# The ranking of layer 1's edges rides on layer 0's first gathers

**Trace summary.** The page is one execution under the profiler, slowest core; times in us unless marked ns, Lnnn a source line. Parts: engine busy times, 40 slices in busy tenths (PEclk is TensorE's granted clock), DMA queues, the critical chain, the costliest instruction groups (busy, mean ns, idle before and its releaser), DMA issues.

```text
span 3183.6 us, 59926 instructions
## 1 busy us (share of the span) xinstructions
PE 2615.5 (82%) x11552; PEld 1171.3 (37%) x11552; DVE 2318.0 (73%) x5186; ACT 1273.2 (40%) x3461; POOL 1956.4 (61%) x2117
## 2 busy tenths in 40 slices
PE   5889999999999999769999766767767666766987
PEld 2124444444444444224544322222222222222443
DVE  6989999999999999545555466666666666664777
ACT  0344444444444444102222244434443444432676
POOL 0237777777777777750000177777777777775664
PEclk9559999999999999759999899899999999975999
DMA  5247777777777777853333488888888888877665
GB/s 188 83 131 204 203 205 204 205 206 205 206 203 207 205 202 207 245 169 91 106 100 99 138 247 249 247 247 249 250 249 247 244 251 250 246 223 176 219 224 187
DMA packets 232876, 638.16 MB, mean 200 GB/s; under 512 B 38024, under 2 KB 38854, under 8 KB 232836
## 3 DMA queue, kind: packets, MB, share of 16 engines
q0 software_dynamic: 144640, 475.92, 53.0%
q1 hardware_dynamic: 87716, 160.50, 14.9%
q10 hardware_dynamic: 480, 1.28, 0.1%
HBM read 560.42 MB, written 77.13 MB: 200 GB/s over the span
## 4 chain that ended last, share of the span: by engine, by line
PE 49%; DMA 15%; DVE 13%; issue 10%; DVEq 8%; ACT 3%; POOL 1%; ACTq 0%; SPq 0%; POOLq 0%
PE ps L925 47%; DMA rows<-table,idx_ring 14%; DVEq L776 5%; DVE acc L715 2%; DVE acc L781 2%; DVE where L736 2%; DVE onehot L702 2%; DVE spot L730 1%; DVEq L709 1%; POOL rows L460 1%; PE ps L1090 1%; PE ps L1093 1%; ACT put L1183 1%; DVE idx_ring L693 1%; DVEq L781 1%
## 5 line engine op out<-in xcount | busy, mean ns | idle before, releaser
L460 POOL DMA_INDIRECT rows<-table,idx_ring x1808 | 1741.4, 963 | 608.5 <-issue 329.6
L925 PE MATMUL ps<-rows,onehot 128*128 128x512 f16 (+1 forms) x5424 | 1149.6, 328 | 399.5 <-DVE acc L781 177.9
L781 DVE TENSOR_TENSOR acc<-acc,ps 128x513 f32 x880 | 606.5, 689 | 418.7 <-PE ps L925 234.6
L925 PEld LDWEIGHTS ps<-rows,onehot 128*128 128x128 bf16 x5424 | 486.2, 101 | 1140.7 <-DVE acc L781 501.2
L925 PE MATMUL ps<-where,put 128*128 128x440 f16 x3328 | 753.9, 348 | 68.1 <-ACT put L1183 67.7
L1182 ACT ACTIVATE put<-spot,flat 128x128 f16<-128x128 f16 x832 | 324.3, 390 | 566.3 <-DVE spot L730 414.8
L925 PE MATMUL ps<-w_b,flat 128*128 128x512 f32 x784 | 415.1, 643 | 1.9
L1236 ACT ACTIVATE onehot<-apart,row_unit 128x512 bf16<-128x512 f16 x220 | 158.7, 722 | 634.1 <-PE ps L925 633.8
L736 DVE TENSOR_SCALAR where<-iota_chunk,hi_ring 128x880 f16<-128x880 f16 x832 | 387.5, 466 | 0.0
L925 PEld LDWEIGHTS ps<-where,put 128*128 128x128 f16 x3328 | 263.7, 96 | 326.5 <-DVE where L736 72.1
L925 PE MATMUL ps<-w_a,flat 128*128 128x512 f32 x784 | 361.1, 604 | 22.5 <-ACT flat L1251 22.4
(11 more groups left out here) (183 smaller groups left out, 1726.6 us busy)
## 6 DMA issues: line engine op xcount, KB each, us to landing
rows<-table,idx_ring POOLq DMA_INDIRECT x1808, 3.8
table<-rows SPq DMA_DIRECT2D x98, 257.0 KB, 3.1
h_scratch<-rows SPq DMA_DIRECT2D x49, 256.0 KB, 2.0
flat<-h_scratch SPq DMA_DIRECT2D x49, 256.0 KB, 6.2
hb_scratch<-flat SPq DMA_DIRECT2D x49, 256.0 KB
u_scratch<-flat SPq DMA_DIRECT2D x49, 256.0 KB, 4.2
rows<-h_scratch SPq DMA_DIRECT2D x49, 256.0 KB, 2.7
flat<-hb_scratch SPq DMA_DIRECT2D x49, 256.0 KB, 3.5
```

Of the source, the lines that this page charges most:

```text
L460: nc.gpsimd.indirect_dma_start(out=rows[:, k % GB, :], out_offset=None, in_=tables[layer][:, :], in_offset=bass.IndirectOffsetOnAxis(ap=id ...
L781: V.tensor_tensor(tile_acc, tile_acc, part, ALU.add).then_inc(s_acc, 1)
L925: return nc.tensor.matmul(*args, skip_group_check=True, **kw)
```

**Timings so far.**

- median of 3 runs: 3186.33 us (3180.39 to 3187.61)
- profiled execution: 3186.0 us, span of its profile 3183.6 us
- mean granted clock of PE: 0.921
- busy PE / DVE / POOL / ACT: 82% / 73% / 61% / 40% of the span
- chain that ended last, by engine: PE 49%, DMA 15%, DVE 13%, issue 10%, DVE's queue 8%
- ranking and fill: from 101.8 us to about 215 us
- layer 0's gathers and sums: from 216 us to 1415 us

**Computes.**

```python
x_l = x @ W_l.T + b_l
agg = jax.ops.segment_sum(x_l[src], dst, num_segments=N_NODES)
deg = jax.ops.segment_sum(ones, dst, num_segments=N_NODES)
x = _layernorm(x + agg / jnp.maximum(deg, 1.0)[:, None] + x @ W_r.T)
# layer 1, on h = x
msg = h[dst] @ W_neigh.T + b_neigh
neigh = jax.ops.segment_sum(msg, src, num_segments=n) / jnp.maximum(deg, 1.0)[:, None]
out = jax.nn.relu(h @ W_self.T + b_self + neigh)
y = _layernorm(h + out) * ln_gamma + ln_beta
x = _layernorm(h + y)
```

**Patch.** The ranking's loop is taken apart. Bin 0 is ranked ahead of the fill; bins 1 to 48 are ranked in layer 0's first six iterations, one for each two chunks, and placing moves from iterations 0 to 51 to iterations 6 to 57. The six ranking iterations are written out one by one. PSUM banks 4 to 7 hold the sums then, so layer 1's ranking is two pairs deep instead of three (`RB`), and the copy of the tile list from banks 6 and 7 moves to the end of `bin_starts`. The position conversions (`places`) stand between the ranking and the placing iterations.

In the fill, POOL packs the scales of all tiles once (two copies) and then makes one copy a tile, which waits for the buffer's earlier write and no longer for ACT. ACT clears four sevenths of `acc` after its last copy; DVE clears the rest with one memset after its last subtraction. DVE hands over the first eight indices before that memset.

```diff
-        RB = 3
+        RB = (3, 2)
+        ACT_CLEARS = 4
+        RANKING = CHUNKS[0] // U - EC // U
+        RIDE = U // GROUP[0]
+        AHEAD = T - RANKING * RIDE
...
+            nc.gpsimd.tensor_copy(tail[:, :, 0], scale[:]).then_inc(s_pack, 1)
+            nc.gpsimd.tensor_copy(tail[:, :, 1:2].bitcast(bf16),
+                                  inv[:].rearrange("p (t o) -> p t o", o=1).to_broadcast([P, T, 2])).then_inc(s_pack, 1)
+            pool.wait_ge(s_pack, 2)
+
+            def tails(i, first=False):
                 for k in range(BATCH):
-                    pool.wait_ge(s_high, BATCH * i + k + 1)
-                    nc.gpsimd.tensor_copy(rows[:, k, 2 * D:2 * D + 2].bitcast(f32), scale[:, ds(BATCH * i + k, 1)])
...
+                    if not first:
+                        pool.wait_ge(s_tab[k], 16 * i)
+                    nc.gpsimd.tensor_copy(rows[:, k, 2 * D:2 * D + 4].bitcast(i32),
+                                          tail[:, ds(BATCH * i + k, 1), :].rearrange("p o c -> p (o c)").bitcast(i32)).then_inc(s_tail, 1)
...
                 link(V.memset(pos, MARK - 1.0))
-
-            def positions(layer, beside=None):
+                dve.wait_ge(s["tile"], 1)
+                n = GROUPS[layer]
+                half = n // 2
+                V.tensor_copy(g_tile[layer][:, 0:n].rearrange("p (h c) -> p h c", h=2),
+                              ps[0:1, 6:8, 0:half]).then_inc(s["list"], 1)
+
+            def bin_rank(layer, b):
...
+                dve.wait_ge(s["used"], T + b + 1)
+                if b:
+                    dve.wait_ge(s["max"], b)
+                at = 2 * (b % RB[layer])
+                V.tensor_tensor(pos.rearrange(halves, h=2), pos.rearrange(halves, h=2), ps[:, at:at + 2, 0:HC],
+                                ALU.max).then_inc(s["max"], 1)
+                if b + MB < T:
+                    make_mask(s, T + b + MB, b + MB)
...
-            positions(1, beside=low)
...
+            for b in range(AHEAD):
+                bin_rank(1, b)
+            for t in range(T):
+                low(t)
+            hand_over(0, 0, 0)
+            dve.wait_ge(s_low, T)
+            V.memset(acc[:, ACT_CLEARS * BATCH:T, :], 0.0).then_inc(s_zero, T // BATCH - ACT_CLEARS)
...
                     hot(layer, i, k, first and layer == 0)
+                    if rank and k % g == g - 1:
+                        bin_rank(1, AHEAD + RIDE * i + k // g)
...
-                    hand_over(0, 0, 0)
                     dve.wait_ge(s_zero, 7)
-                    chunks(0, 0, first=True, place=True)
-                    with dve.Fori(1, EC // U) as i:
-                        chunks(0, i, place=True)
-                    with dve.Fori(EC // U, iters - 1) as i:
-                        chunks(0, i)
-                    chunks(0, iters - 1, last=True)
+                    for i in range(RANKING):
+                        chunks(0, i, first=(i == 0), rank=True)
+                    places(1)
+                    chunks(0, RANKING, place=0)
+                    with dve.Fori(1, EC // U - 1) as c:
+                        chunks(0, c + RANKING, place=c)
+                    chunks(0, iters - 1, last=True, place=EC // U - 1)
...
-                for b in range(T):
-                    pe.wait_ge(s["mask"], T + b + 1)
...
+                for b in range(AHEAD if layer else T):
+                    rank_bin(layer, b)
                 pe.wait_ge(s["list"], 1)
...
+                    if rank and k % g == 0:
+                        rank_bin(1, AHEAD + RIDE * i + k // g)
...
             with act.Fori(1, T // BATCH) as i:
                 high(i)
-                clear(i - 1)
-            clear(T // BATCH - 1)
+            for i in range(ACT_CLEARS):
+                clear(i)
```

More of the change, by code:

```diff
@@ L425, in _ @@
             pool.wait_ge(s_scale, 1)
[L426 to L433 removed]
+            nc.gpsimd.tensor_copy(tail[:, :, 0], scale[:]).then_inc(s_pack, 1)
[3 more added lines that the diff above has]
+            def tails(i, first=False):
+                for k in range(BATCH):
+                    if not first:
+                        pool.wait_ge(s_tab[k], 16 * i)
+                    nc.gpsimd.tensor_copy(rows[:, k, 2 * D:2 * D + 4].bitcast(i32),
+                                          tail[:, ds(BATCH * i + k, 1), :].rearrange("p o c -> p (o c)").bitcast(i32)).then_inc(s_tail, 1)
+            tails(0, first=True)
+            with pool.Fori(1, T // BATCH) as i:
+                tails(i)
             for layer in range(2):
@@ L604, in bin_starts, with places @@
                 link(V.memset(pos, MARK - 1.0))
-            def positions(layer, beside=None):
+                dve.wait_ge(s["tile"], 1)
[4 more added lines that the diff above has]
+            def bin_rank(layer, b):
                 s = lists[layer]
                 halves = "p (h c) -> p h c"
-                for b in range(T):
[L611 to L618, removed]
+                dve.wait_ge(s["used"], T + b + 1)
[6 more added lines that the diff above has]
+                    make_mask(s, T + b + MB, b + MB)
+            def places(layer):
+                dve.wait_ge(lists[layer]["max"], T)
                 link(V.tensor_scalar(inta, pos, -MARK, None, ALU.add))
@@ L623, in positions @@
                 link(V.tensor_copy(lo, intb))
[L624 to L628, removed]
             def unpack(layer):
@@ L648, in _ @@
                 bin_starts(0)
-                positions(0)
+                for b in range(T):
+                    bin_rank(0, b)
+                places(0)
                 def bin_column(c, k, first=False):
@@ L679, in _, with hand_over @@
             dve.wait_ge(s_scale, 1)
+            def hand_over(layer, i, half):
+                V.tensor_scalar(loc_ring[:, half * H:half * H + H], g_loc[layer][:, ds(i * U + half * H, H)],
+                                -1.0 if layer else 1.0, None, ALU.mult)
+                V.tensor_copy(idx_ring[:, half * H:half * H + H],
+                              g_idx[layer][:, ds(i * U + half * H, H)]).then_inc(s_idx, 1)
             def low(t):
@@ L749, in add_beta, with chunks @@
                 V.tensor_tensor(hbout, hin, vec[4], ALU.add).then_inc(s_lhb, 1)
-            def chunks(layer, i, first=False, last=False, place=False):
+            def chunks(layer, i, first=False, last=False, place=None, rank=False):
                 g = GROUP[layer]
@@ L761, in chunks @@
                         dve.wait_ge(s_idx, (layer * CHUNKS[0]) // H + 2 * i + 2)
-                    if place:
-                        spots(i, k, first)
+                    if place is not None:
+                        spots(place, k, isinstance(place, int) and place == 0)
                     hot(layer, i, k, first and layer == 0)
+                    if rank and k % g == g - 1:
+                        bin_rank(1, AHEAD + RIDE * i + k // g)
                     if k % g == 0 and k // g >= 2:
@@ L965, in prepare, with rank_bin @@
                 pe.wait_ge(s["starts"], 1)
-                for b in range(T):
-                    pe.wait_ge(s["mask"], T + b + 1)
[L968 to L979, removed]
-                pe.wait_ge(s["list"], 1)
+                for b in range(AHEAD if layer else T):
+                    rank_bin(layer, b)
+                pe.wait_ge(s["list"], 1)
+            def rank_bin(layer, b):
+                s, depth = lists[layer], RB[layer]
+                pe.wait_ge(s["mask"], T + b + 1)
+                if b >= depth:
+                    pe.wait_ge(s["max"], b - depth + 1)
+                for n in range(3):
+                    for h in range(2):
+                        cols = slice(h * HC, (h + 1) * HC)
+                        bank = ps[:, 2 * (b % depth) + h, 0:HC]
+                        if n == 0:
+                            mm(bank, tri_mark[:], mask[(T + b) % MB][:, cols], start=True, stop=False)
+                        else:
+                            last = mm(bank, pick[b // PICK][:, b % PICK, :], (start_hi, start_lo)[n - 1][:, cols],
+                                      start=False, stop=(n == 2))
+                last.then_inc(s["used"], 1)
             def place(layer, col, k, start=False, stop=False):
@@ L1021, in side_product, with sums @@
                     last.then_inc(s_lproj, 1)
-            def sums(layer, i, first=False, placing=None):
+            def sums(layer, i, first=False, placing=None, rank=False):
                 g = GROUP[layer]
@@ L1026, in sums @@
                     if placing is not None:
-                        place(1, U * i + k, k, start=(placing == "first" and k == 0),
-                              stop=(placing == "last" and k == U - 1))
+                        place(1, U * placing + k, k, start=(isinstance(placing, int) and placing == 0 and k == 0),
+                              stop=(isinstance(placing, int) and placing == EC // U - 1 and k == U - 1))
+                    if rank and k % g == 0:
```

(7 more changed lines are left out.)

8 lines of the change are left out of this document (3 added, 5 removed).

**Outcome.** The edit saved 1.5% of the run time.

The changed kernel takes 3134.13 us (median of 8 runs, 3131.39 to 3140.3), the kernel before 3183.41 us (8 runs, 3179.4 to 3187.61): a ratio of 0.9846, 95% interval 0.9836 to 0.9857. The profiled execution took 3132.14 us, 53.9 less than the one of before, where 54.7 were forecast; the medians lie 49.3 us apart.

A forecast was written before the change was run, and what follows sets the result against it. PE was taken to pace the ranking, gathers layer 0. Terms -70.0, +3.2, +7.2, +3, +4.1, -4, -3.2 and +5 summed to -54.7 us from 3186.0, giving 3131 us, range 3110 to 3172.

The forecast's parts named there:

- fill: With bins 1 to 48 gone, tiles take 0.75 us and the last subtraction ends at 140.9 instead of 210.9: -70.0 us.
- last subtraction to first one-hot: Between fill and ride, clears hold the first one-hot until 12.1 us after the last subtraction, against 8.9 before: +3.2 us.
- ride with its start: Layer 0's first six iterations: 48 pairs at 2.65 us instead of 2.50 cost +7.2 us, two slow first pairs +3.
- conversions, ring lead, loads no longer beside gathers: Conversions before placing +4.1 us; eight gathers issued instead of three -4; loads no longer holding up plain gathers -3.2.
- loads at the end: After the last placing, loads take 12 us, where transposes began 6.8 us after the last sums: +5 us.
- three times as fast without PE: In the old ranking, PE sets the pace of a stage that could otherwise go three times as fast.
- The upper bound: In the fill, a tile takes 1.0 us if landings stretch from 3.0 to 5.2 us once writes queue.
- the lower bound: In the ride, a pair takes 2.50 us, the time its two gathers need.
- The two pairs at 4.15: At the ride's start PE is at the lower clock after idling, so two pairs take 4.15 us: +3 us.
- the first two rivals: Ride stays at half clock, 3200 us, chance 0.14; its clock alternates as in the plain stretch, 3164 us, chance 0.14.
- the third: Fill does not speed up, as the writes themselves hold the 2.31 us beat: 3207 us, chance 0.04.
- of a weaker kind: In the ride, ranking matmuls weaker than placing's fill the sums' gaps; the clock is expected above 0.61.

**Why the prediction came out, step by step.**

The two profiled executions, by the terms of the sum (us):

| step | forecast | measured |
|---|---|---|
| fill: end of the last subtraction, 210.89 to 147.82 | -70.0 | -63.1 |
| last subtraction to first one-hot, 8.87 to 11.74 | +3.2 | +2.9 |
| ride with its start: 280.62 - 159.56 = 121.06, against 48 x 2.50 | +10.2 | +1.1 |
| conversions, ring lead, loads no longer beside gathers: the rest to the last sums | -3.1 | -1.0 |
| loads at the end: 6.84 to 14.66 before the transposes | +5 | +7.8 |
| after that | 0 | -1.5 |
| sum | -54.7 | -53.9 |

The mechanism was right in the main: the ranking's bins held the fill up, and they cost almost nothing beside gathers. But PE set the old pace only just ahead of DVE, which the prediction left out where it has the stage go three times as fast without PE. With PE at the full clock a bin still took 1.95 us instead of 2.31, by DVE's work, and the earlier trace rows had DVE as busy as PE (114.56 of 127 us). The forecast came out because the change takes the bins off both engines; a tile gained 1.41 us, of which PE's full clock alone gives 0.36. Two terms were mis-sized, by 6.9 and 9.1 us, and they and the smaller misses nearly cancelled: that the sum came within 1 us is luck.

- **The fill**: I took 0.75 us a tile, near the floor of 0.69; it came to (147.07 - 104.03)/48 = 0.90 (the first subtraction began at 104.03). The floor was worked out from writes that had gaps between them. Without gaps the same bytes took 41.6 us of all engines instead of 34.0, 0.85 a tile, and the landings 4.5 us. The upper bound, 1.0 at 5.2 us to landing, came from the right mechanism, which gives 0.90 at the 4.5 us measured; the choice near the floor was the miss. The run with half the bytes showed that the pace goes with the bytes written.
- **The ride**: I took 2.65 us a pair for hand-overs and late rows; the steady pair takes the gathers' 2.50, the lower bound. The two pairs at 4.15 were seen as 4.08 and 3.92, and the gathers issued ahead let the next pair follow after 2.33, so that the whole ride cost 1.1 us.
- **The clock** rose as argued, so the first two rivals fell, and the third with the fill. The reason, matmuls "of a weaker kind", fits the widened ranking, in which 49 rows or 128 made the difference; what in the ride raised the clock no run parts. The Trainium skill (TensorE: Matmul & The Clock Gate, section "What's actually happening") says that activity releases the throttle; the old ranking disagrees if activity is PE's busy time, at 0.50 with PE busy for 114 of 127 us, and the widened one agrees, at 1.00 with PE 62% busy.
- **The clears** came out as forecast, by the same rows: ACT's four ran from 146.94 to 159.37, and the first one-hot came 11.7 us after the last subtraction, where 12.1 were forecast.
- **The conversions** cost more than the +4.1: POOL's 5.1 us and the lower clock behind them (the clock was at 0.50 from 283.8 to 290.6 us). With the ring's lead and the freed gathers that came to -1.0 in place of -3.1, a difference within the scatter of that long stretch.
- **The loads**: 12 us were counted from the last placing to the landing of them all, which took 15.0. The issues were not in the sum: the second weight left only at 1357.27, 2.8 us after the first bias vector, and then took 12.2 us.

**What to carry to other kernels.**

Before a floor is taken from a share of busy time, ask what that share becomes once the gaps close: here the same writes cost a fifth more engine time when they ran almost without pause. Work that an engine does slowly for want of full operands can be laid beside work that is bound elsewhere; look then at what the move pushes behind it on each queue, here the conversions on DVE and the weights on SP, each worth some 7 us by its run's ratio. And of edits worth less than the scatter of one long stretch, the trace can show the step while the time can't.

**What the runs showed of the hardware.**

Widening four of a bin's six matmuls from 49 rows to 128, with nothing but zeros in the added rows, took the granted clock from 0.50 for the whole ranking to 1.00 from its sixth microsecond on. After an idle stretch the clock of the same ride rose 8.2 us after the first one-hot in the changed kernel's profile and 16.2 us after it in that with the clears between the copies. The Trainium skill (TensorE: Matmul & The Clock Gate, section "What's actually happening") says that the number of matmuls at the lower clock differs from run to run; these traces agree, one profile of each kernel. A write of 257 KB landed in 3.0 us beside the old ranking (DMA engines used to 0.30), in 4.5 in the new fill (0.83), and one of 128 KB in 2.0 (0.49).
